# Three tables of expert tiles in place of two, sixteen homes for loaded rows and eight for results

**Trace summary.** How to read it: one execution, slowest core, us unless ns; L and a number is a source line. 1 busy time by engine, 2 the same in 40 slices (tenths; PEclk the granted TensorE clock), 3 DMA queues, 4 the chain that set the end, 5 groups by cost and what they waited for, 6 DMA issues and landing times. The chain is left out here.

```text
span 443.9 us, 8286 instructions
## 1 busy us (share of the span) xinstructions
PE 337.3 (76%) x1977; PEld 276.0 (62%) x1978; DVE 284.5 (64%) x1055; ACT 245.3 (55%) x666; POOL 177.2 (40%) x245
## 2 busy tenths in 40 slices
PE   0676467765849475998899459999999999995580
PEld 0353445463818274977798358888888888884230
DVE  6899999999999999777756013333333333331286
ACT  3724356657575656478755125666566566563054
POOL 0000000284757665767677723433344444444000
PEclk9998588889697888999999689999999999998596
DMA  7311202030303122123221221111111111110935
GB/s 223 121 31 40 72 1 71 6 103 19 113 14 107 33 90 61 38 82 76 56 67 60 74 61 39 54 43 46 49 48 48 48 48 42 48 32 30 312 110 145
DMA packets 30096, 30.62 MB, mean 69 GB/s; under 512 B 4352, under 2 KB 24832, under 8 KB 30064
## 3 DMA queue, kind: packets, MB, share of 16 engines
q1 hardware_dynamic: 25744, 21.33, 17.4%
q0 software_dynamic: 4320, 8.92, 6.0%
HBM read 18.23 MB, written 12.01 MB: 68 GB/s over the span
## 5 line engine op out<-in xcount | busy, mean ns | idle before, releaser
L400 POOL DMA_INDIRECT lists<-rows,slot_u x64 | 82.4, 1288 | 19.2 <-issue 18.6
L1336 PE MATMUL ps<-w_down,h_T 128*128 x568 | 76.1, 277 | 0.9 <-ACT gate L597 0.9
L1145 DVE TENSOR_TENSOR rot<-ps,u 128x512 f32<-128x512 f32 x71 | 49.0, 690 | 43.0 <-PE ps L1319 39.5
L431 POOL DMA_INDIRECT results<-gate,x_in x71 | 69.9, 984 | 13.8 <-POOL carrier L430 11.2
L1139 DVE TENSOR_TENSOR pb_rows<-ps,pb_hi 128x128 fp32r<-128x128 f32 x71 | 20.5, 289 | 80.3 <-ACT pb_hi L582 80.2
L1336 PEld LDWEIGHTS ps<-w_down,h_T 128*128 128x128 f32 x568 | 69.9, 194 | 1.3 <-issue 1.3
L1319 PE MATMUL ps<-w_hi,pb_hi 128*128 x142 | 63.9, 450 | 4.1 <-DVE rot L1145 4.1
L592 ACT ACTIVATE h_T<-ps 128x512 f32<-128x512 f32 x71 | 42.5, 599 | 36.1 <-PE ps L1326 36.0
L1319 PE MATMUL ps<-w_hi,pb_rows 128*128 x142 | 57.6, 406 | 0.0
L1319 PE MATMUL ps<-w_lo,pb_hi 128*128 x142 | 57.5, 405 | 0.0
L587 ACT ACTIVATE u<-ps 128x512 f32<-128x512 f32 x71 | 42.5, 599 | 21.0 <-PE ps L1319 20.5
(11 more groups left out here) (172 smaller groups left out, 657.1 us busy)
## 6 DMA issues: line engine op xcount, KB each, us to landing
x_in<-lists SPq DMA_DIRECT2D x71, 65.0 KB, 1.8
raw<-experts SPq DMA_DIRECT2D x8, 512.0 KB, 4.0
w_hi<-results SPq DMA_DIRECT2D x8, 512.0 KB, 7.4
w_down<-experts SPq DMA_DIRECT2D x8, 256.0 KB, 4.3
out<-xt SPq DMA_DIRECT2D x8, 256.0 KB, 2.5
results<-gate,x_in POOLq DMA_INDIRECT x71, 2.3
lists<-rows,slot_u POOLq DMA_INDIRECT x64, 2.5
lists<-raw SPq DMA_DIRECT2D x8, 65.0 KB, 1.7
```

The lines of the kernel that those rows point to most:

```text
L400: nc.gpsimd.indirect_dma_start(lists, bass.IndirectOffsetOnAxis(ap=slot_u[:, t.mod, j:j + 1], axis=0), rows[:, t.mod, j // TOPK, j % TOPK, ...
L431: nc.gpsimd.indirect_dma_start(results, bass.IndirectOffsetOnAxis(ap=x_in[:, t.mod, DEST:DEST + 1].bitcast(U32), axis=0), y_out[:, t.mod % ...
L1145: vec_.tensor_tensor(hidden[:, t.mod % 2, :], ps_gu(t, 1), silu[:, t.mod % 2, :], ALU.mult).then_inc(S.m_h, 1)
L1336: last = pe.matmul(ps_y, h_T[:, t.mod % 2, c * P:(c + 1) * P], w_down_cols[:, bass.ds(col + c * D, D)], start=(c == 0), stop=(c == IC - 1))
```

**Timings so far.**

- time, median of three: 447.24 us (447.18 to 448.1)
- the profiled execution's own time: 445.69 us
- its span in the profile: 443.9 us
- PE busy: 337.3 us, 76% of the span
- DVE, ACT, POOL busy: 284.5, 245.3, 177.2 us

**Task.**

```python
def reference(...):                      # x: (16, 256, 128)
    x = x + _layernorm(_L0_attn_ref(_layernorm(x, axis=-1), ...), axis=-1)
    x = x + _layernorm(_L0_ffn_ref(_layernorm(x, axis=-1), gate_w, wg, wu, wd), axis=-1)
    return x

def _moe_forward(x, gate_w, wg, wu, wd): # E, I, K = (8, 512, 2)
    x_flat = x.reshape(-1, h)
    logits = x_flat @ gate_w.T
    top_v, top_i = jax.lax.top_k(logits, K)
    probs = softmax(top_v)
    combine = einsum('tk,tke->et', probs, one_hot(top_i, E))
    for e in range(E):                   # a scan in the original
        hidden = silu(x_flat @ wg[e].T) * (x_flat @ wu[e].T)
        acc = acc + combine[e][:, None] * (hidden @ wd[e].T)
    return acc.reshape(b, s, h)
```

**Patch.** It makes a third table: the first still has tiles 0 to 23 from four token tiles, a middle one has tiles 24 to 31 from five, and the last has 32 to 70. The portions of the drain are dealt out over 32 slots, the first table moves into the first stage's last slot, the eight scatters of token tile 6 are issued in one block, as those of token tile 7 were, and the eight pad writes go in pairs ahead of the loads of tiles 26, 27, 28 and 29. Loaded rows have sixteen homes, results eight buffers, and the loop is unrolled sixteen times. In the diff, lines that only rename `link` to `in_turn`, `step(t, 8)` to `step(t, UNROLL)` and the like are left out.

```diff
@@ -45,6 +45,9 @@
...
+UNROLL = 16
+SENDS = 8
+MIDDLE = 32
...
@@ -149,9 +152,9 @@
...
-        expert_slot(lambda k, s=s: step(s - k, 8) if 0 <= s - k < TILES else None)
+        expert_slot(lambda k, s=s: step(s - k, UNROLL) if 0 <= s - k < TILES else None)
...
-    assert s == EARLY
+    assert s == MIDDLE
...
@@ -239,19 +242,19 @@
...
-        tab = sb("tab", [P, 6, E])
-        early = sb("early", [P, E + 1])
+        tab = sb("tab", [P, 5, E])
+        gone = sb("gone", [P, E + 1])
...
-        tile_e = setup[:, 0:(TILES - EARLY) * E].rearrange("p (t e) -> p t e", e=E)
-        tile_f = sb("tile_f", [P, 2, TILES - EARLY])
+        tile_e = sb("tile_e", [P, TILES - MIDDLE, E])
+        tile_f = sb("tile_f", [P, 2, TILES - MIDDLE])
...
-        x_in = sb("x_in", [P, 8, ROW])
+        x_in = sb("x_in", [P, UNROLL, ROW])
...
-        y_out = gate[:].rearrange("p (k d) -> p k d", d=D)
+        y_out = sb("y_out", [P, SENDS, D])
...
@@ -342,7 +345,7 @@
...
-                wait(sp, m_sent[t.mod % 4], (ring(t, 4)[1] - 1) * 16)
+                wait(sp, m_sent[t.mod % SENDS], (ring(t, SENDS)[1] - 1) * 16)
...
@@ -350,27 +353,37 @@
                 sp.wait_ge(scattered[k], 16 * J * LISTED // 2)
             sp.wait_ge(S.first_table, 1)
             for t in range(EARLY // 2):
-                load_rows(step(t, 8))
+                load_rows(step(t, UNROLL))
             sp.wait_ge(S.pads, 1)
             sp.dma_start(lists[SPARE_AT:LISTS, :].rearrange("(k p) c -> p k c", p=P),
                          pad_rows[:, E:E + SPARE, :]).then_inc(S.padded, 16)
             for t in range(EARLY // 2, EARLY):
-                load_rows(step(t, 8))
+                load_rows(step(t, UNROLL))
+
+            sp.wait_ge(scattered[LISTED % 2], 16 * J * (LISTED // 2 + 1))
+            sp.wait_ge(S.middle_table, 1)
+            for t in range(EARLY, MIDDLE - 6):
+                load_rows(step(t, UNROLL))
 
             sp.wait_ge(S.ends, 1)
             for e in range(E):
                 end = sp.value_load(list_end[0:1, e:e + 1], min_val=0, max_val=SPARE_AT - P)
                 sp.dma_start(lists[bass.ds(end, P), :], pad_rows[:, e, :]).then_inc(S.padded, 16)
+                if e % 2 and e < E - 1:
+                    load_rows(step(MIDDLE - 6 + e // 2, UNROLL))
+            for t in range(MIDDLE - 3, MIDDLE):
+                load_rows(step(t, UNROLL))
+
             sp.wait_ge(S.table, 1)
             sp.wait_ge(S.padded, 16 * (E + 1))
             for k in range(2):
                 sp.wait_ge(scattered[k], 16 * J * NT // 2)
 
-            pipeline(sp, TILES, 4, 8, lambda at: load_rows(at(0)) if at(0) else None, done=EARLY)
-
-
-            for k in range(4):
-                sp.wait_ge(m_sent[k], 16 * ((TILES - 1 - k) // 4 + 1))
+            pipeline(sp, TILES, 4, UNROLL, lambda at: load_rows(at(0)) if at(0) else None, done=MIDDLE)
+
+
+            for k in range(SENDS):
+                sp.wait_ge(m_sent[k], 16 * ((TILES - 1 - k) // SENDS + 1))
             pairs = results[0:PAD_DEST, :].rearrange("(g p k) d -> p g k d", p=P, k=TOPK)
             for t in range(NT):
                 sp.dma_start(pair[:, t], pairs[:, t * TT:(t + 1) * TT, :, :]).then_inc(f_loaded[t], 16)
@@ -429,29 +442,30 @@
                 wait(pool, S.carried, t.n)
                 nc.gpsimd.tensor_tensor(carrier[:, 2:3], con[:, 0:1], con[:, 0:1], ALU.add).then_inc(S.carried, 1)
                 nc.gpsimd.indirect_dma_start(results, bass.IndirectOffsetOnAxis(ap=x_in[:, t.mod, DEST:DEST + 1].bitcast(U32), axis=0),
-                                             y_out[:, t.mod % 4, :], None).then_inc(m_sent[t.mod % 4], 16)
+                                             y_out[:, t.mod % SENDS, :], None).then_inc(m_sent[t.mod % SENDS], 16)
 
             def drain():
                 for _ in scatter(step(4, 2), 2):
                     pass
                 sent(step(4, 2))
                 padding()
-                yield from steps(8)
+                yield from steps(12)
                 yield from scatter(step(5, 2), 2)
                 sent(step(5, 2))
+                yield from steps(4)
+                for _ in scatter(step(6, 2), 8):
+                    pass
                 yield from steps(3)
-                yield from scatter(step(6, 2), 4)
-                yield from steps(2)
                 for _ in scatter(step(7, 2), 8):
                     pass
-                yield from steps(EARLY - 17)
+                yield from steps(MIDDLE - 22)
 
             def expert_slot(at):
                 if at(3):
                     send(at(3))
 
             between(drain(), expert_slot)
-            pipeline(pool, TILES, 4, 8, expert_slot, done=EARLY)
+            pipeline(pool, TILES, 4, UNROLL, expert_slot, done=MIDDLE)
 
 
         @block.scalar
@@ -619,30 +633,31 @@
...
+                square(step(7, 2))
+                yield from steps(2)
...
-                square(step(7, 2))
...
+                yield from steps(3)
+                h_norm(step(7, 2))
+                yield
+                row_norm(step(6, 2))
+                yield
+                rT_out(step(6, 2))
...
-                h_norm(step(7, 2))
-                yield
-                row_norm(step(6, 2))
-                yield
-                rT_out(step(6, 2))
-                yield
...
-                yield
+                yield from steps(2)
...
-                yield from steps(EARLY - 17)
+                yield from steps(MIDDLE - 22)
...
-            pipeline(act, TILES, 8, 8, expert_slot, done=EARLY)
+            pipeline(act, TILES, 8, UNROLL, expert_slot, done=MIDDLE)
...
@@ -999,6 +1014,8 @@
...
+                if at(0).n == NT - 1:
+                    first_table()
...
@@ -1010,44 +1027,40 @@
...
-            in_line(NT, 5, 2, slot)
...
+            table_steps = [0]
...
+            def in_turn(ins):
+                table_steps[0] += 1
...
+                dve.wait_ge(S.table_step, table_steps[0])
...
@@ -1055,36 +1068,48 @@
             def first_table():
 
                 dve.wait_ge(S.c_slot, LISTED)
-                dve.wait_ge(S.b_h, NT - 1)
-                whole_tiles(taken, False)
-                running_sum(taken)
-                link(vec_.tensor_scalar(jump, taken, -float(P), float(CAP), ALU.mult, ALU.add))
-                link(vec_.memset(tile_col[:], 0))
+                whole_tiles(left, False)
+                running_sum(left)
+                in_turn(vec_.tensor_scalar(jump, left, -float(P), float(CAP), ALU.mult, ALU.add))
+                in_turn(vec_.memset(tile_col[:], 0))
+                in_turn(vec_.memset(gone[:], 0.0))
                 experts_of(0, EARLY)
                 rows_of(0, EARLY, lambda f: None, S.first_table)
 
-            def early_counts():
-
-                link(vec_.tensor_tensor(before, taken, upto, ALU.subtract))
-                link(vec_.tensor_scalar(before, before, float(EARLY), None, ALU.add))
-                link(vec_.memset(early[:, E:E + 1], 0.0))
-                link(vec_.scalar_tensor_tensor(early_tiles, before, 0.0, taken, ALU.max, ALU.min))
-
-            def second_table():
+            def now_done(n):
+
+                in_turn(vec_.tensor_tensor(before, left, upto, ALU.subtract))
+                in_turn(vec_.tensor_scalar(before, before, float(n), None, ALU.add))
+                in_turn(vec_.scalar_tensor_tensor(before, before, 0.0, left, ALU.max, ALU.min))
+                in_turn(vec_.tensor_tensor(gone[:, 0:E], gone[:, 0:E], before, ALU.add))
+
+            def what_is_left(up):
+                whole_tiles(taken, up)
+                in_turn(vec_.tensor_tensor(left, taken, gone[:, 0:E], ALU.subtract))
+                running_sum(left)
+                in_turn(vec_.tensor_tensor(jump, gone[:, 1:E + 1], taken, ALU.subtract))
+                in_turn(vec_.tensor_scalar(jump, jump, float(P), float(CAP), ALU.mult, ALU.add))
+
+            def rows_from(start, n, signal):
+                rows_of(start, n, lambda f: in_turn(vec_.scalar_tensor_tensor(
+                    f, gone[:, 0:1].broadcast_to([P, n]), float(P), f, ALU.mult, ALU.add)), signal)
+
+            def middle_table():
+                dve.wait_ge(S.c_slot, LISTED + 1)
+                what_is_left(False)
+                experts_of(EARLY, MIDDLE - EARLY)
+                rows_from(EARLY, MIDDLE - EARLY, S.middle_table)
+
+            def last_table():
                 dve.wait_ge(S.c_slot, NT)
-                dve.wait_ge(S.b_h, NT)
-                whole_tiles(taken, True)
-                link(vec_.tensor_tensor(left, taken, early_tiles, ALU.subtract))
-                running_sum(left)
-                link(vec_.tensor_tensor(jump, early[:, 1:E + 1], taken, ALU.subtract))
-                link(vec_.tensor_scalar(jump, jump, float(P), float(CAP), ALU.mult, ALU.add))
-                experts_of(EARLY, TILES - EARLY)
-                yield
-                rows_of(EARLY, TILES - EARLY, lambda f: link(vec_.scalar_tensor_tensor(
```

(101 more changed lines are left out.)

**Effect.** Run time went down by 3.0%.

| | before | after |
|---|---|---|
| time, median | 447.21 us (446.61 to 448.1, 4 runs) | 433.69 us (432.72 to 435.59, 4 runs) |
| ratio | | 0.9697, 95% interval 0.9672 to 0.9723 |
| span of the profiled execution | 443.9 us | 430.6 us |
| PE busy | 337.3 us | 333.7 us (77%) |

The account below looks back on a forecast made before the run. The prediction took TensorE to bound the time where the change acts. From 447.2 us it took 15.7 off for the hand-over, added 1.5 for the pads and took off 1 for the first load: 432; forecast 432.5 us, range 429 to 438.

Parts of the forecast that it names:

- the buffers: Between the tables: with sixteen homes and eight result buffers, a 10 us scatter block no longer stops loads or results; unsized.
- The hand-over: TensorE from 240 to 275 us, between the tables: two holes and a lower clock; nearly all of 15.7 us comes off.
- The scatters and the middle table: Last eight scatters, put behind the send of tile 19, end two tiles before tile 32 is needed.
- the longer run of tiles ahead of the last table: 32 tiles ahead of the last table let its last eight scatters end before tile 32 is needed; no size.
- the pad writes in pairs: Pad writes, 1.1 us each, go in pairs between loads with 2.8 us per tile to spend; no gain sized.
- The 1.5 us set against the pads: Loads around the pad writes: a pair and a load outlast one tile, costing about 1.5 us.
- The first table, forecast to start the expert stage 1 us earlier: First table moved ahead of its group's last list scatter: the first load may start about 1 us sooner.

**Why the prediction was right in its time, and where its terms missed.**

**The main cause.** Most of the gain comes from the homes for loaded rows. A load waits for the send that frees its home, and with sixteen homes that send is sixteen tiles back and no longer eight. (In all kernels a load goes out only when the tile four before it was turned, so sixteen homes do not make the loads run further ahead.) In the kernel before, the load of tile 22 waited for the send of tile 14, which stood on GpSimd's queue behind eight list scatters (10 us). The loads of tiles 22 and 23 stood in turn on SyncE's queue ahead of the eight pad writes, which could have gone long before: the lists' ends were known at 232 us, the first write went out at 252.5 us, and with the buffers it went at 238.0 us. The kernel before: the lists' ends on VectorE, the send of tile 14, the loads of tiles 22 and 23.

```profile
231.69 0.35 DVE L1132 CAST list_end<-next_free 128x8 int32<-128x8 f32 x1
...
247.54 0.98 POOL L431 DMA_INDIRECT results<-gate,x_in  x1 [0.16 <-POOL carrier L430]
...
249.94 1.75 SPq L346 DMA_DIRECT2D x_in<-lists  x2
```

So one late send made two holes in TensorE, 6.57 and 4.65 us, and a low clock behind both. Sixteen homes alone in the old kernel gave 436.51 us for 446.83 us; eight result buffers alone gave 447.57 us, nothing; both together 431.58 us for 446.73 us. So the homes give 10.3 us by themselves, and the result buffers add to that only once the homes are there: with four of them ScalarE still waited 5.41 us for a send, and TensorE 3.81 us for ScalarE. The other way round, the changed kernel with eight homes and four results took 444.34 us. The Trainium skill (DMA: Bandwidth & Descriptors, section "Anatomy of one DMA — SWDGE (gpsimd) path") says that DMA engines do not wait on semaphores and that any such wait happens on the issuing sequencer before dispatch. These traces agree: the pad writes went out 14.5 us earlier (237.97 us for 252.50 us) once the loads ahead of them on SyncE no longer waited for a send.

**The hand-over.** From 240 to 275 us the kernel before did 19 us of steady work in 35, and the prediction took nearly all of these 15.7 us off, less 1.5 us for the pad writes. Right: 14.86 us came out between tiles 21 and 25, and the granted clock from 240 to 275 us went from 0.80 to 1.00. The steady pace was read as 2.80 us a tile, from a count in a window; from turning to turning it is 2.84 us, and by that the hand-over had 15.8 us to give. The scatters and the middle table were also placed as forecast, but for one tile: the last block of eight stood behind the send of tile 18 (253.56 us) and not of 19. The load of tile 32 went out behind it at 268.75 us, and the tile was turned at 277.34 us without a wait.

**What closes it.** The prediction gave the buffers, the longer run of tiles ahead of the last table and the pad writes in pairs their parts without a size. The runs size them. With the larger buffers alone in the old kernel, its order leaves a hole of 1.7 us ahead of tile 24. The middle table, the 32 slots and the pairs close it, but the tiles around it take 1.6 us longer, and the sum does not move. TensorE has side work of the last token tiles between tiles 20 and 22 there, where the kernel with only the buffers has none: tiles 19 to 23 took 13.79 us for 12.03 us. Windows of the kernel with only the buffers, from tile 3 to 23, to 24 and to 32, and then of the changed kernel (first two numbers: length and PE busy):

```profile
175.96:247.85 71.89, 67.77 (x475) 59.38 (x476) 49.82 (x220) 48.66 (x130) 52.67 (x72) 1.00 0.25 71
247.85:252.41 4.56, 3.00 (x21) 2.50 (x20) 0.98 (x2) 2.10 (x5) 3.85 (x7) 1.00 0.24 74
252.41:275.32 22.91, 22.91 (x153) 20.32 (x153) 7.87 (x16) 13.57 (x31) 12.43 (x21) 1.00 0.24 65
```

```profile
178.08:251.14 73.06, 68.15 (x477) 59.28 (x476) 51.20 (x228) 48.13 (x130) 46.90 (x65) 1.00 0.22 60
251.14:253.99 2.85, 2.85 (x21) 2.53 (x20) 2.58 (x10) 1.73 (x4) 2.47 (x5) 1.00 0.35 100
253.99:277.34 23.35, 23.00 (x154) 20.22 (x153) 9.41 (x21) 13.85 (x32) 18.88 (x30) 1.00 0.38 95
```

99.36 us and 99.26 us for the same 29 tiles. TensorE's work is nearly the same (93.68 and 94.00 us busy); it idles 4.1 us in the first stretch of one and 4.9 us in that of the other.

**The 1.5 us set against the pads.** No such cost is in the changed kernel: TensorE waits for no load there. The order with pairs has little to win either; with the eight writes in one block behind the load of tile 31 TensorE waited 0.59 us for a load, and the pairs are worth 0.5 to 0.9 us.

**The first table, forecast to start the expert stage 1 us earlier.** This step failed. The first load did go out earlier (164.00 us for 166.11 us, and 1.4 us earlier if both are counted from VectorE's 2.28 us product of token tile 6, which comes ahead of the table in both kernels). But tile 1 was turned 2.35 us later, and 3 us later counted from that product. The earlier load had next to nothing to give. In the kernel before TensorE waited 3.44 us for it, but ScalarE, which takes the turned tile, was busy until 168.20 us and then waited only 0.19 us:

```profile
167.95 0.33 PE L1310 MATMUL ps<-con,x_in 128*128 128x128 f32 x1 [3.44 <-DMA x_in<-lists]
168.00 0.20 ACT L612 ACTIVATE small<-vec 128x1 f32<-128x1 f32 x1
...
168.40 0.28 ACT L582 ACTIVATE pb_hi<-ps 128x128 fp32r<-128x128 f32 x1 [0.19 <-PE ps L1310]
```

The changed kernel, from its timeline:

```profile
163.45 0.19 POOL L423 TENSOR_TENSOR carrier<-con 128x1 f32<-128x1 f32 x1 [1.83 <-DMA lists<-rows,slot_u]
...
164.00 12.77 SPq L349 DMA_DIRECT2D x_in<-lists  x7
...
164.46 0.20 PE L1310 MATMUL ps<-onehot,less_b 128*128 128x64 bf16 x1 [2.58 <-DVE onehot L909]
...
169.93 1.28 ACT L626 ACT_TABLE_LOAD   x1
...
172.13 0.45 PE L1341 MATMUL ps<-con,x_in 128*128 128x128 f32 x1 [3.23 <-DVE pb_rows L1170]
```

The rows were being loaded from 164.00 us, but the table's 3.2 us of VectorE steps stood ahead of the routing that TensorE's count waited for (line 1310, 2.58 us), and of the first stage's last products behind the count. ScalarE had to take those out of PSUM and load its table (169.93 us) before it could touch the first tile. Those products also ran at a lower clock (0.50 from 166 to 168 us, where the kernel before had 1.00), and of that some 0.6 us reached ScalarE's table load. With the first table computed behind the first stage again the 3 us were back: 34.77 us from the product of token tile 6 to tile 1, where the changed kernel took 37.65 us and the kernel before 34.61 us. So the row read for the prediction (the load 1.4 us behind the landed scatter) was right, and 0.2 us at most was to be won by it: an earlier load helps only if the engines that use it are free too. The page's slices already had VectorE at nine tenths and more through that stage.

**What no step had.** Behind the last tile 1.5 us were won, and no edit touches the work of that stage. It is the clock. The windows from TensorE's first product of the third stage, before and then after (the granted clock is the third number from the end):

```profile
415.60:422.00 6.40, 6.39 (x8) 2.69 (x9) 1.82 (x15) 0.00 (x0) 0.00 (x0) 0.52 1.10 348
```

```profile
403.70:410.00 6.30, 6.30 (x11) 2.81 (x12) 2.65 (x22) 0.00 (x0) 0.00 (x0) 0.74 1.09 352
```

The matmuls began at 1.2 GHz in both, after a wait of 8.8 and 8.7 us, and the first stretch then had a mean of 0.52 before and 0.74 after. That is 6.1 us of 6.4 at 1.2 GHz before and 3.3 us of 6.3 after; half of the difference, 1.4 us, is the estimate of what it cost, and the 28 products there took 15.30 and 13.90 us. In the profiled executions of all eight kernels these products took 13.78 to 15.30 us, so nothing ties what was won here to the change. The Trainium skill (TensorE: Matmul & The Clock Gate, section "What's actually happening") says that how many matmuls run cold, that is at 1.2 GHz, at a start differs from run to run of one kernel. With one trace for each kernel that is not shown here as it stands; between the five kernels with the first table behind the first stage, the same start of the expert stage had the full clock back near 173 us in three and near 179 us in two.

So the time came out near the forecast (a sum of 432 us, 432.5 us forecast, 433.69 us measured) in part by luck. The term for the first table had the wrong sign, -1 us forecast and +2.35 us measured, and what the hand-over gave beyond its forecast (14.86 us for 14.2) and the 1.5 us behind the last tile in part cancelled it. The kernel with only the buffers, a change of two sizes and a loop, took 431.58 us.

**What to carry to other kernels.**

When an engine idles for a load, follow the wait to the end of the chain, and see what else stands in the same queue behind the blocked entry: here a full ring of homes blocked a load, and the load blocked writes that had been ready for 20 us. Add depth to that ring first, and measure it alone before tables or orders are rebuilt; here the rebuilt order on top of it moved 29 tiles from 99.36 us to 99.26 us. Do not put new steps on the busiest engine of a stage to release a transfer earlier, unless the engines that use the transfer are waiting for it alone; here that sent the first load 1.4 us earlier and started the stage that used it 3 us later.

**What the runs showed of the hardware that was not expected.**

The time until TensorE's clock came back at the start of the expert stage differed by 6 us between kernels with nearly the same work there: the granted clock was 1.00 from 173 us in the kernel before, and 0.50 until 178 us and 0.58 from 178 to 180 us in the changed kernel with the first table computed behind the first stage again. It was worth 1.3 us between tiles 1 and 3, as much as some of the effects that were being told apart. A pair of pad writes and a load together took 3.3 us of SyncE's queue (254.47 to 257.79 us) against 2.84 us for a tile, and this did not hold TensorE up over three pairs.
